# Perceiver layer on one core: expert choice reads PSUM, the last bias add moves ahead of scatters, one subtraction moves to GpSimd

## What was changed

In `choose` the marked ranks go to the second part of the PSUM bank that holds the logits, in place of an SBUF tile. They are made straight from the logits and the maximum, one instruction for each half of 128 tokens, before the maximum is subtracted; the one-hot compares them with the best rank. The subtraction is now the last instruction, so that its semaphore, which TensorE's `turn_prob` also waits for, is raised last. In the last round GpSimd adds the bias before a scatter instead of after it. The low part of the first turned context is made by GpSimd, ahead of its first two context subtractions. TensorE's `keep_busy` matmuls in the last rounds become 2 and 1 around `count` instead of 1 ahead of it, and 8 instead of 6 at the end.

```diff
             (cross attention, GpSimd, ahead of its loop)
+            pool.wait_ge(ct_hi, 1)
+            pool.tensor_tensor(ct[:, 0, 1, :, :], traw[:, 0, :, :], fp(ct[:, 0, 0, :, :]), ALU.subtract).then_inc(ct_lo, 1)
             subtract(0, 0)
             subtract(0, 1)
...
             (cross attention, VectorE, between)
-                if g is None:
-                    ct_low(n, 0)
...
+                    if g is None:
+                        dve.wait_ge(ct_lo, 1)
                     ct_low(n, 1)
...
             (self attention, GpSimd, rounds)
+                if r == G - 1:
+                    add_bias(r)
                 if 0 <= r - 3 < G - 2:
                     scatter(r - 3)
...
-                if 0 <= r < G:
+                if 0 <= r < G - 1:
                     add_bias(r)
...
             def choose(i):
                 logits = l_b[:, 0:KC * EXPERTS].rearrange("p (t e) -> p t e", t=KC)
-                ranks = rank[:, :].unsqueeze(1).broadcast_to(wide)
+                cand = l_b[:, KC * EXPERTS:2 * KC * EXPERTS].rearrange("p (t e) -> p t e", t=KC)
                 dve.wait_ge(l_full, i + 1)
                 dve.tensor_reduce(lmax[:, :, 0], logits, AX.X, ALU.max).then_inc(picked, 1)
-                dve.wait_ge(picked, i * 3 + 1)
+                dve.wait_ge(picked, i * 4 + 1)
+                for t in range(KC):
+                    dve.scalar_tensor_tensor(out=cand[:, t], in0=logits[:, t], scalar=lmax[:, t, :], in1=rank[:, :], op0=ALU.is_ge, op1=ALU.mult).then_inc(picked, 1)
+                dve.wait_ge(picked, i * 4 + 3)
+                if i >= 2:
+                    dve.wait_ge(slot_ok, i - 1)
+                dve.tensor_reduce(best[:, s, :, 0], cand, AX.X, ALU.max).then_inc(picked, 1)
+                dve.wait_ge(picked, i * 4 + 4)
+                if i >= 2:
+                    dve.wait_ge(n_full, i - 1)
+                dve.tensor_tensor(onehot[:, s], cand, best[:, s].broadcast_to(wide), ALU.is_equal).then_inc(onehot_ok, 1)
                 if i >= 2:
                     dve.wait_ge(lexp_ok, i - 1)
                 dve.tensor_tensor(logit[:, s], logits, lmax[:, :, :].broadcast_to(wide), ALU.subtract).then_inc(logit_ok, 1)
-                dve.wait_ge(logit_ok, i + 1)
-                dve.scalar_tensor_tensor(out=cand[:, :, :], in0=logit[:, s], scalar=0.0, in1=ranks, op0=ALU.is_ge, op1=ALU.mult).then_inc(picked, 1)
-                dve.wait_ge(picked, i * 3 + 2)
-                if i >= 2:
-                    dve.wait_ge(slot_ok, i - 1)
-                dve.tensor_reduce(best[:, s, :, 0], cand[:, :, :], AX.X, ALU.max).then_inc(picked, 1)
-                dve.wait_ge(picked, i * 3 + 3)
-                if i >= 2:
-                    dve.wait_ge(n_full, i - 1)
-                dve.tensor_tensor(onehot[:, s], ranks, best[:, s].broadcast_to(wide), ALU.is_equal).then_inc(onehot_ok, 1)
...
             (self attention, TensorE, rounds)
-                if r >= G:
+                if r == G:
+                    keep_busy(pe, q_b, ident, 2)
+                if r == G + 1:
                     keep_busy(pe, q_b, ident, 1)
                 if 0 <= r - 2 < G:
                     count(r - 2)
+                if r == G:
+                    keep_busy(pe, q_b, ident, 1)
...
-            keep_busy(pe, q_b, ident, 6)
+            keep_busy(pe, q_b, ident, 8)
```

More of the change, by code:

```diff
@@ L954, in self_attention @@
         esum = sb("esum", [P, 2, KC, 1])
-        cand = sb("cand", [P, KC, EXPERTS])
         best = sb("best", [P, 2, KC, 1])
```

## The program it belongs to

```python
x = x + cross_attention(layernorm(x), ctx, ctx)          # 16 heads of 64
x = x + self_attention(layernorm(x))                     # 16 heads of 16, alibi bias
x = x + ffn(layernorm(x))                                # 32 experts, top 1

def ffn(xt):                                             # T = 4096 tokens, C = 160
    probs = softmax(xt @ w_router); top1 = argmax(probs); gate = probs[t, top1]
    onehot = one_hot(top1, 32)
    pos = cumsum(onehot, axis=0)[t, top1] - 1
    accepted = pos < C
    slot = where(accepted, top1 * C + pos, 32 * C)
    buf = zeros(32 * C + 1, 256).at[slot].set(xt)
    y = (silu(buf @ w_gate) * (buf @ w_up)) @ w_down     # for each expert
    return xt + where(accepted, y[slot] * gate, 0)
```

## The kernel as it stood

| | us |
|---|---|
| median of 3 runs (lowest to highest) | 1686.19 (1685.72 to 1686.92) |
| the profiled execution | 1688.1 |
| its span | 1686.2 |
| PE / DVE / ACT / POOL busy | 1640.1 / 1132.3 / 998.4 / 908.9 |
| cand on L1363, the 16 together, share of the span in the chain | 2% |

### One profiled run, no edit

How to read it: one execution, slowest core, us unless ns; L and a number is a source line. 1 busy time by engine, 2 the same in 40 slices (tenths; PEclk the granted TensorE clock), 3 DMA queues, 4 the chain that set the end, 5 groups by cost and what they waited for, 6 DMA issues and landing times. The chain is left out here.

```text
span 1686.2 us, 43201 instructions
## 1 busy us (share of the span) xinstructions
PE 1640.1 (97%) x13962; PEld 1428.7 (85%) x13962; DVE 1132.3 (67%) x2450; ACT 998.4 (59%) x2549; POOL 908.9 (54%) x1070
## 2 busy tenths in 40 slices
PE   7999999999999999999999999999999999997998
PEld 6888888888888898989888888888887798885897
DVE  6677767676767677676666676777666588994222
ACT  5656566666666666656565656565665576663221
POOL 5827373645546463728182828273735467775233
PEclk9999999999999999999999999999999999998999
DMA  5413241323323241414150404142512255655792
GB/s 182 131 53 107 62 113 59 100 73 86 88 71 100 59 106 53 119 40 122 37 137 29 137 27 132 51 108 60 128 60 76 73 172 174 175 171 161 227 330 72
DMA packets 133401, 179.62 MB, mean 107 GB/s; under 512 B 30728, under 2 KB 74508, under 8 KB 132944
## 3 DMA queue, kind: packets, MB, share of 16 engines
q1 hardware_dynamic: 128432, 166.14, 34.6%
q0 software_dynamic: 4480, 12.14, 1.9%
q10 hardware_dynamic: 416, 0.39, 0.1%
HBM read 143.11 MB, written 37.04 MB: 107 GB/s over the span
## 5 line engine op out<-in xcount | busy, mean ns | idle before, releaser
L395 POOL TENSOR_TENSOR prob<-prob,rinv 128x512 f32<-128x512 f32 x224 | 229.5, 1046 | 452.9 <-DVE rinv L626 452.8
L742 PE MATMUL s_bank<-ct,qu 128*128 128x258 f32 x3072 | 425.2, 288 | 3.3 <-ACT prob L499 1.6
L742 PEld LDWEIGHTS s_bank<-ct,qu 128*128 128x128 f32 x3072 | 392.0, 190 | 25.0 <-ACT prob L499 14.8
L742 PE MATMUL u_bank<-pt,cs 128*128 128x512 f32 x1536 | 378.8, 395 | 0.3 <-ACT pt L467 0.3
L499 ACT ACTIVATE prob<-s_bank,negmax 128x257 f32<-128x257 f32 x512 | 241.7, 474 | 223.2 <-DVE negmax L622 213.2
L742 PEld LDWEIGHTS u_bank<-pt,cs 128*128 128x128 f32 x1536 | 279.8, 188 | 58.6 <-ACT pt L467 0.5
L622 DVE TENSOR_REDUCE negmax<-s_bank 128x1 f32<-128x257 f32 x512 | 204.7, 417 | 80.7 <-PE s_bank L742 80.7
L618 DVE TENSOR_SCALAR u<-u_bank,c_last_group 128x512 f32<-128x512 f32 x128 | 96.1, 751 | 182.2 <-ACT u L488 182.2
L488 ACT ACTIVATE u<-u_bank,c_last_group 128x512 f32<-128x512 f32 x128 | 88.2, 689 | 149.8 <-PE u_bank L742 149.8
L388 POOL TENSOR_TENSOR cs<-craw,cs 128x512 fp32r<-128x512 f32 x128 | 170.7, 1333 | 10.3
L598 DVE TENSOR_TENSOR pt<-pt_bank,pt 128x512 fp32r<-128x512 f32 x256 | 172.5, 678 | 0.1
(11 more groups left out here) (204 smaller groups left out, 2623.1 us busy)
## 6 DMA issues: line engine op xcount, KB each, us to landing
ct_raw<-in_ctx_t SPq DMA_DIRECT2D x128, 258.0 KB, 2.7
craw<-in_ctx SPq DMA_DIRECT2D x128, 256.0 KB, 3.5
w_expert<-in_w_ffn SPq DMA_DIRECT2D x96, 256.0 KB, 3.9
clast<-in_ctx SPq DMA_DIRECT2D x128, 128.0 KB, 3.7
buf_d<-empty_rows SPq DMA_DIRECT2D x16, 642.5 KB, 6.3
rows<-buf_d SPq DMA_DIRECT2D x32, 257.0 KB, 3.2
v_d<-v_sb SPq DMA_DIRECT2D x16, 272.0 KB
v_bd<-v_d SPq DMA_DIRECT2D x64, 68.0 KB, 2.5
```

Of the source, the lines that this page charges most:

```text
L395: pool.tensor_tensor(half, half, rinv[:, b % 2, :].unsqueeze(2).broadcast_to([P, RT, P]), ALU.mult).then_inc(p_scaled, 1)
L742: mm = pe.matmul(out, w, m, start=first and i == 0, stop=last and i == len(terms) - 1)
```

## Timing with the edit

The edit saved 0.67% of the run time.

| | before | after |
|---|---|---|
| median, us | 1686.59 (6 runs, 1685.72 to 1687.47) | 1675.71 (6 runs, 1671.56 to 1677.63) |
| ratio | | 0.9933, 95% interval 0.992 to 0.9946 |
| the profiled execution, us | 1688.1 | 1673.62 |
| its span, us | 1686.2 | 1671.8 |

The change makes the kernel 10.9 us faster. The times of the changed kernel spread over 6 us, those of before over 2, and the profiled execution of the changed kernel lies 2.1 us under its median, that of before 1.5 above its own, so the spans differ by more (14.4 us) than the medians.

What follows compares the result with a forecast made beforehand. The prediction took a loop of waits through TensorE, VectorE, GpSimd and ScalarE to bound the steady rounds. Savings of 13 us there, about 1 and another 1 at the end and 0.7 at the start, about 16, gave 1670 us, between 1662 and 1679.

Steps and rivals of the forecast that it cites:

- that term: Steady rounds of self attention: choose gives back some 2.0 us, the round falls from 13.6 to 12.4 us, 13 us over eleven rounds.
- one of its reasons: Steady rounds of self attention: not all of choose's saving counts, as the early rounds' floor of 12.06 us has no count.
- the second reason: Steady rounds of self attention: GpSimd's own sequence of scatter, bias, sums and slots is nearly as long as the round.
- The rival with a time of 1694 us: Choose: both new instructions still held by GpSimd, turn_prob some 0.7 us later each round, about 1694 us; chance of slower 0.02.
- The end of the stage: Last rounds and router: extra keep_busy gives back about 1 us, the earlier bias and shorter choose another 1.
- The start: Start of cross attention: VectorE rid of one subtraction may give 0.7 us.

## Review

### Why the prediction was right, and where one of its steps was not

**Main cause.** The kernel is 10.9 us faster (1686.59 to 1675.71) because the cand instruction of choose, which marks each expert that reaches the largest logit with its rank, no longer waits for GpSimd. Before, it read the logits and the ranks from SBUF and took 2.49 us in a steady round of self attention, ending 0.1 us after GpSimd's softmax subtraction; now its two halves, which read the logits from PSUM, take 0.42 us together in the middle of that subtraction. The round falls from 13.62 to 12.44 us, 12.95 us over eleven rounds. With everything but the new choice in place the kernel took 1686.1 us (1687.5 for the kernel before beside it); with the new choice but both inputs of cand in SBUF it took 1687.8, with 13.67 us a round, although cand's output was still in PSUM and the instruction halved. The Trainium skill's page "SBUF — State Buffer", section "Who interferes with whom", says that a VectorE instruction with two SBUF inputs contends with a GpSimd instruction that reads SBUF and one with at most one such input, outside the modes that use two ports, does not; the trace agrees, with 2.49 us for the one and 0.42 for the other.

**The size of that term was right, one of its reasons was not.** The prediction put the new round at 12.4 us, not at the 11.6 that 2 us less of choose would leave. It gave two reasons: the early rounds, which stand at 12.06 us on TensorE, have no count in them (the matmuls that count the tokens of each expert), and GpSimd's own sequence is nearly as long. The first is a wrong reading. The early round from 1351.10 to 1363.16 us does hold a count, on L1553; the chain of waits of the kernel before has it:

```profile
1357.83 0.46 PE bank L1553 x5
```

So 12.06 us is the floor with the count, and the added 0.3 us had no ground there. The round measured 12.44, and VectorE's share of the whole chain fell from 5% to 0%: choose's saving of about 2 us a round is worth 1.18, the rest has gone to the next limits. These are TensorE, whose work fills most of the chain, and in three stretches of the eleven rounds GpSimd's sequence from scatter to subtraction with ScalarE behind it, as the second reason had it. How much of the 0.38 us above the floor each of them costs is not shown; that 12.4 came out so closely is in part luck.

**The rival with a time of 1694 us did not come**, since it needed the new instructions still to be held. That rival meant that choose stays as long and that turn_prob, which TensorE runs behind its last instruction, starts 0.7 us later in each round. The kernel with both inputs of cand in SBUF came close to it, with turn_prob waiting for the last instruction of choose as well, and took 1687.8 us: a round was 0.05 us longer than before, not 0.7.

**The end of the stage was the step that failed.** The prediction let it gain 2 us, from more keep_busy work, the earlier bias and the shorter choose. The last router product, which it pointed at, did fall, from 1.91 to 1.08 us, but from the last scores to the experts the profiled execution lost 1.7 us (37.60 became 39.33). Rounds that are 1.2 us shorter carry the same three expert weight loads of 256 KB, so the last store of v (to memory, from where it is loaded again as v_bd, the form that the mix of attention weights and v reads) takes longer among them: 4.6 us instead of 3.2. The last round has no projections of a next group in front of its mix, so there TensorE waited 1.74 us for v_bd, and ran on at the lower of its two clocks (granted clock 0.50 between 1516 and 1518 us): the mix took 2.04 us instead of 1.17, the projection 2.78 instead of 1.99. The residual behind that projection came 2.4 us later after the last scores than before (16.1 instead of 13.8); by the end of the last router product 1.2 us of delay were left, so part of the gain that was forecast did come, and at the experts it was 1.7. The cause was shown by moving two of those loads behind the store. With the new choice alone the kernel took 1681.9 us and the stretch 43.5; with the loads moved as well 1673.7 and 36.5, with a store of 2.5 us. In the whole change the same move shortened the store from 4.6 to 2.4 us and the stretch from 39.3 to 37.25. All profiles agree: the last store took 3.0 to 3.2 us in the three kernels with rounds of 13.6 to 13.7 us, 4.6 to 5.0 in the three with rounds of about 12.4 to 12.5, and 2.4 to 2.5 in the two with the loads moved. With the store out of the way, the kernel with the new choice alone had the shorter stretch (36.5 against 37.25 with the extra keep_busy and the earlier bias add, one profile each), so no gain of these two shows there.

**The start was sized right, though the two profiles seem to say otherwise.** The prediction gave 0.7 us for the subtraction that left VectorE; the traces differ there by 3.2. Most of that is TensorE's clock: between 10 and 30 us the granted clock was 0.86 before and 1.00 after. The lines of the view by stretches (core, then the stretch, its length, busy times and counts of PE, PEld, DVE, ACT and POOL, clock, DMA share, GB/s), before:

```profile
10.00:30.00 20.00, 16.36 (x147) 14.73 (x148) 14.33 (x25) 13.31 (x27) 16.36 (x9) 0.86 0.64 211
```

and with the new choice and the two moved loads, a kernel whose start is that of before:

```profile
10.00:30.00 20.00, 15.40 (x156) 13.61 (x156) 16.18 (x28) 14.34 (x30) 16.36 (x9) 1.00 0.68 210
```

That same start, at the full clock, reached the first turn of a softmax at 34.55 us, not at 37.01 as in the profile of before; the changed start reached it at 33.77. So the moved subtraction is worth 0.8 us, and the other 2.5 are clock that one execution got and another did not. Two more profiles agree, both at 0.91 between 10 and 30 us: 35.31 with the start of before, 34.64 with the changed one. Of the predicted 16 us (13 from the rounds, 2 from the end, 0.7 from the start) the traces thus show 12.95, a loss of 1.7 and 0.8, together 12.1; the medians show 10.9.

**What stays open.** With the new choose alone the kernel saved 5.6 us (1687.5 to 1681.9), with the whole change 10.9. Of these 5.2 us the moved subtraction explains 0.8 and the extra keep_busy 1.7 (1677.4 without it), neither clear of the spread. The profiled spans of the two differ by 9.7 us: 2.1 up to the scores of group 4, 3.2 in the eleven rounds, where one round with the choose alone took 15.4 us, and 4.2 from the last scores to the experts. In that round TensorE stood still for 1.26 us among its scores and the granted clock behind it was 0.70; why it stood still is not shown. The choose alone ranged from 1675.7 to 1683.3 us over four runs, and the profiled one is the slowest, so much of this may be chance. In another place, too, the clock differs from one profile to the next: in five of the eight profiles the granted clock between 1324 and 1336 us was 0.86, and the second scores of self attention came 12.6 to 12.9 us behind the first; in the other three, before and after among them, it was 1.00 and they came 11.5 to 11.6 behind. One of the five is the changed kernel with the old keep_busy, which runs the same instructions up to there. What the earlier bias add is worth by itself was not measured. Nor was the spread of 6 us over the changed kernel's runs explained.

### What to carry to other kernels

A small VectorE instruction that takes ten times as long as a neighbour of its size, and ends just behind a GpSimd instruction, is probably held by it: look at where its two inputs lie, and let one come from PSUM if it already stands there. When a loop is shortened, work out the next limit before counting the gain (here 1.18 us of 2), and then look at what runs at a fixed amount per round, such as prefetch loads: they come closer together, and a small transfer that somebody waits for can be slowed, as the last store of v was here. At the last round, where the work that hid such a transfer has run out, issue it ahead of the prefetch.

### What the runs showed of the hardware that was not expected

The held VectorE instruction got no turn between GpSimd instructions that followed each other. In the timeline before:

```profile
1459.60 1.20 POOL L1105 TENSOR_TENSOR token_row<-x_tile,token_row 128x512 f32<-128x512 f32 x1
...
1460.40 2.49 DVE L1363 SCALAR_TENSOR_TENSOR cand<-logit,rank 128x64 f32<-128x64 f32 x1
...
1462.88 0.19 POOL L1113 TENSOR_SCALAR first_slot<-best 128x2 f32<-128x2 f32 x1
```

Cand began at 1460.40, during `sum_z`, stayed through the end of that and through both halves of the subtraction, and ended only as `slots` began, at 1462.89. The price of the hold was thus the whole run of GpSimd's work, not the one instruction that was on at the time; the same instruction took 0.22 us in the rounds where it was not held.

Moving 512 KB of loads out of the way halved a store of 272 KB, from 4.6 to 2.4 us with the whole change and from 4.96 to 2.5 with the choice alone.
